# A decoder block in float32: reordering weight pieces, one norm tile and the beta additions at the head of the feed-forward stage

## The edit

The fourth up piece and the fourth down piece change places in the order of loading and splitting: the up piece is now number 6 and the down piece number 7. On TensorE the transposes of the sixth norm tile, `norm(5)`, stand ahead of `up(0, 3)` and no longer behind it; ScalarE and VectorE evacuate that tile earlier in their orders too. `down(0, 0)` waits for the first three down pieces at its start and for the fourth only ahead of its seventh block. The wait of ScalarE for the last output projection, which frees the room of the fourth up piece, stands ahead of piece 6. On GpSimd the power for the eighth tile's norm goes between pieces 6 and 7, and of the eight additions of beta to x (128x512 each) two stay where all eight were; the other six stand one by one behind the powers of the results.

```diff
--- before.py
+++ after.py
@@ -55,7 +55,7 @@
 C_KV, C_Q = 0, 1
 EARLY = {name: n for n, name in enumerate(
     ["lx5", "lx6", (1, C_KV), (1, C_Q), (1, C_Q + 1), (2, C_KV), (2, C_Q), (2, C_Q + 1), "lx7"])}
-FFN = ("ln0 ln1 lat00 lat01 up00 ln2 ln3 up01 latt0 ln4 up02 up03 ln5 lat10 lat11 ln6 ln7 latt1 "
+FFN = ("ln0 ln1 lat00 lat01 up00 ln2 ln3 up01 latt0 ln4 up02 ln5 up03 lat10 lat11 ln6 ln7 latt1 "
        "up10 up11 up12 up13 lat20 lat21 latt2 up20 up21 up22 up23 lat30 lat31")
 SELF_END = "kt0 kt1 q4 q5 q6 q7 lx0 lx1 lx2 lx3 lx4 ckv cq0 cq1"
 FIRST = ("*ln0 *ln1 *kv0 *ln2 *ln3 *kv1 *ln4 *ln5 *kv2 *ln6 *ln7 *kv3 "
@@ -283,8 +283,9 @@
             if stage_no < 3:
                 at, width = PIECES[n % 6]
                 return (w_hi, w_lo)[part][:, at:at + width], width
-            if 3 <= n < 7:
-                return (dn_hi, dn_lo)[part][:, (n - 3) * 1024:(n - 2) * 1024], 1024
+            if n in (3, 4, 5, 7):
+                down = min(n - 3, 3)
+                return (dn_hi, dn_lo)[part][:, down * 1024:(down + 1) * 1024], 1024
             up = min(n, 3)
             return (w_hi, w_lo)[part][:, up * 1024:(up + 1) * 1024], 1024
 
@@ -386,7 +387,7 @@
                 with sp.Fori(0, NG - 1) as turn:
                     load_attention_pieces(Place(2, half, turn),
                                           w_cross[bass.ds(turn + 1, 1)].rearrange("o p n -> (o p) n"), range(6), 1)
-                for n, source in enumerate((4, 5, 6, 0, 1, 2, 3, 7)):
+                for n, source in enumerate((4, 5, 6, 0, 1, 2, 7, 3)):
                     load_piece(Place(3, half), w_ffn[source], n)
                 sp.wait_ge(k_sum.sem, Place(3, half).at(k_sum, 0))
                 sp.dma_start(gamma, gamma_in.to_broadcast([P, D])).then_inc(gamma_ld.sem, 16)
@@ -767,7 +768,7 @@
                     if q == 0 and m in (0, 1, 2):
                         pieces_split(place, m)
                     elif q == 0:
-                        pieces_split(place, 7)
+                        pieces_split(place, 6)
                     tokens = slice(q * 256, (q + 1) * 256)
                     to = acc_bank(at, A3[half][f"up{q}{m}"])
                     for f in range(2):
@@ -799,10 +800,11 @@
 
                 def down(q, t):
                     i = 2 * q + t
-                    if i == 0:
-                        pieces_split(place, 6)
                     pe.wait_ge(y_free.sem, at(y_free, i - 1))
                     for f in range(INNER // P):
+                        if i == 0 and f in (0, 6):
+
+                            pieces_split(place, 5 if f == 0 else 7)
                         if t == 0 and f % 2 == 0:
                             pe.wait_ge(ht_hi_done.sem, at(ht_hi_done, 4 * q + f // 2 + 1))
                             pe.wait_ge(ht_lo_done.sem, at(ht_lo_done, 4 * q + f // 2 + 1))
@@ -856,8 +858,8 @@
                 output_half(3, 1)
                 norm(4)
                 up(0, 2)
+                norm(5)
                 up(0, 3)
-                norm(5)
                 latent(1)
                 down(0, 0)
                 norm(6)
@@ -1207,17 +1209,17 @@
                 split_piece(place, 5)
                 rectify(0, 1)
                 latent_hi(0)
+
+                act.wait_ge(y_rdy.sem, at(y_rdy, 0))
                 split_piece(place, 6)
-
-                act.wait_ge(y_rdy.sem, at(y_rdy, 0))
-                split_piece(place, 7)
                 norm_hi(4)
                 hidden_hi(0, 0)
                 hidden_hi(0, 1)
                 rectify(0, 2)
+                norm_hi(5)
+                split_piece(place, 7)
                 hidden_hi(0, 2)
                 rectify(0, 3)
-                norm_hi(5)
                 hidden_hi(0, 3)
                 norm_hi(6)
                 norm_hi(7)
@@ -1692,10 +1694,10 @@
                 hidden_lo(0, 0)
                 hidden_lo(0, 1)
                 square(0, 2)
+                norm_lo(5)
                 hidden_lo(0, 2)
                 norm(6)
                 square(0, 3)
-                norm_lo(5)
                 hidden_lo(0, 3)
                 norm(7)
                 latent(1)
@@ -1910,8 +1912,8 @@
                 split_piece(place, 5)
                 layernorm_rstd(at, 0, 6)
                 split_piece(place, 6)
+                layernorm_rstd(at, 0, 7)
                 split_piece(place, 7)
-                layernorm_rstd(at, 0, 7)
                 def beta_added(i):
                     pool.wait_ge(ln_xn.sem, at(ln_xn, i + 1))
                     nc.gpsimd.tensor_tensor(x[:, i, :], x[:, i, :], beta[:], ALU.add).then_inc(xb_done.sem, 1)
@@ -1920,16 +1922,19 @@
                     pool.wait_ge(y_ve.sem, at(y_ve, i + 1))
                     rsqrt(yrs[:, i % 2:i % 2 + 1], yve[:, i % 2:i % 2 + 1], 1).then_inc(y_rs.sem, 1)
 
-                for i in range(NT):
-                    beta_added(i)
+                beta_added(0)
+                beta_added(1)
                 for i in range(4):
                     result_rsqrt(i)
+                    beta_added(i + 2)
                 if half == 0:
                     later = Place(1, 1)
                     layernorm_rstd(later.at, 0, 0)
                     layernorm_rstd(later.at, 0, 1)
                 result_rsqrt(4)
+                beta_added(6)
                 result_rsqrt(5)
+                beta_added(7)
                 if half == 0:
                     for n in range(3):
                         split_piece(later, n)
```

## What the kernel has to compute

```
x = x + self_attention(layernorm(x))              # 32 heads of 16, 8 key heads, causal
x = x + cross_attention(layernorm(x), ctx)        # 32 heads of 128, 8 key heads, RMS-normed q and k
x = x + ffn(layernorm(x))

def ffn(h):
    route  = sum(top_2(h @ gate_w))               # 8 gate logits
    shared = relu(h @ up_w)**2 @ down_w           # up 512x1024, down 1024x512
    routed = (((h @ fc1_w) @ expert_w) * route) @ fc2_w
    return layernorm(shared + routed) * gamma + beta
```

## Baseline

| | |
|---|---|
| median of 3 runs | 1681.53 us (1680.64 to 1682.7) |
| the profiled execution | 1682.23 us, span 1680.5 us |
| TensorE (PE) busy | 1616.6 us, 96% of the span |
| VectorE (DVE) busy | 1110.1 us, 66% |
| ScalarE (ACT) busy | 751.1 us, 45% |
| GpSimd (POOL) busy | 626.1 us, 37% |
| chain that ended last | PE 89%, DVE 6%, ACT 2%, issue 2% |

### Profiler output for the unedited kernel

The page is one execution under the profiler, slowest core; times in us unless marked ns, Lnnn a source line. Parts: engine busy times, 40 slices in busy tenths (PEclk is TensorE's granted clock), DMA queues, the critical chain, the costliest instruction groups (busy, mean ns, idle before and its releaser), DMA issues.

```text
span 1680.5 us, 41393 instructions
## 1 busy us (share of the span) xinstructions
PE 1616.6 (96%) x17048; PEld 1323.6 (79%) x17048; DVE 1110.1 (66%) x1985; ACT 751.1 (45%) x1402; POOL 626.1 (37%) x515
## 2 busy tenths in 40 slices
PE   5899999999999999989988999999999999999898
PEld 5556788888888888878865578888888888887797
DVE  4477767676666776784544868676675766768743
ACT  2575535354454444431225745455353553544221
POOL 3484423334243342570124834243232342434500
PEclk9999999999999999999999999999999999999999
DMA  4210112021020120121112102021020110201100
GB/s 168 64 44 2 33 34 63 0 62 44 19 62 6 56 61 8 52 82 42 48 63 63 33 1 65 2 63 31 31 62 0 62 44 19 69 12 57 34 19 26
DMA packets 26254, 71.59 MB, mean 43 GB/s; under 512 B 3136, under 2 KB 3392, under 8 KB 26176
## 3 DMA queue, kind: packets, MB, share of 16 engines
q1 hardware_dynamic: 26176, 70.48, 13.5%
HBM read 66.27 MB, written 4.19 MB: 42 GB/s over the span
## 4 chain that ended last, share of the span: by engine, by line
PE 89%; DVE 6%; ACT 2%; issue 2%; POOL 1%; DMA 1%; POOLq 0%; SPq 0%; DVEq 0%; ACTq 0%
PE acc L431 14%; PE acc L432 13%; PE acc L433 13%; PE y L431 10%; PE y L433 10%; PE y L432 10%; PE quad L709 5%; PE quad L738 4%; PE y L475 2%; PE y L722 2%; PE quad L622 2%; PE quad L637 1%; PE acc L449 1%; DVE xn_lo L1254 1%; DVE kv L1415 1%
## 5 line engine op out<-in xcount | busy, mean ns | idle before, releaser
L1760 POOL TENSOR_TENSOR qkrs<-qkve,mhalf 128x10 f32<-128x10 f32 x64 | 125.0, 1952 | 326.3 <-DVE qkve L1407 326.3
L431 PE MATMUL acc<-w_hi,xn_hi 128*128 128x512 f32 (+1 forms) x576 | 227.8, 396 | 11.2 <-DVE xn_lo L1254 11.2
L431 PE MATMUL y<-w_hi 128*128 128x512 f32 x576 | 231.4, 402 | 3.5 <-DVE w_lo L1254 1.9
L432 PE MATMUL y<-w_lo,w_hi 128*128 128x512 f32 x576 | 224.6, 390 | 0.0
L433 PE MATMUL y<-w_hi,w_lo 128*128 128x512 f32 x576 | 224.5, 390 | 0.0
L432 PE MATMUL acc<-w_lo,xn_hi 128*128 128x512 f32 (+1 forms) x576 | 221.3, 384 | 0.0
L433 PE MATMUL acc<-w_hi,xn_lo 128*128 128x512 f32 (+1 forms) x576 | 219.5, 381 | 0.0
L1756 POOL TENSOR_TENSOR w_lo<-stage,w_hi 128x1024 fp32r<-128x1024 f32 (+1 forms) x88 | 171.8, 1961 | 83.0 <-ACT w_hi L897 78.9
L1330 DVE TENSOR_TENSOR x<-y,x 128x512 f32<-128x512 f32 x128 | 88.3, 690 | 141.7 <-PE y L433 141.7
L1401 DVE TENSOR_REDUCE qkss<-kspace 128x4 f32<-128x512 f32 x128 | 87.3, 682 | 109.8 <-ACT kspace L936 109.1
L431 PE MATMUL acc<-w_hi,cx_hi 128*128 128x256 f32 x512 | 149.7, 292 | 1.7 <-DVE xn_lo L1254 1.7
(11 more groups left out here) (140 smaller groups left out, 3741.6 us busy)
## 6 DMA issues: line engine op xcount, KB each, us to landing
stage<-in_w_cross SPq DMA_DIRECT2D x64, 512.0 KB, 3.7
stage<-in_w_cross SPq DMA_DIRECT2D x32, 256.0 KB, 2.8
stage<-in_w_ffn SPq DMA_DIRECT2D x16, 512.0 KB, 3.6
x<-in_x SPq DMA_DIRECT2D x8, 512.0 KB, 4.0
stage<-in_w_self SPq DMA_DIRECT2D x8, 512.0 KB, 4.5
kt<-in_ctx SPq DMA_DIRECT2D x16, 256.0 KB, 3.0
out_x<-x SPq DMA_DIRECT2D x16, 256.0 KB, 2.0
stage<-in_w_self SPq DMA_DIRECT2D x4, 256.0 KB, 4.0
```

The source lines that it names most:

```text
L431: nc.tensor.matmul(target, l_hi, r_hi, start=first, stop=False)
L432: nc.tensor.matmul(target, l_hi, r_lo, start=False, stop=False)
L1760: return nc.gpsimd.tensor_tensor(target, source, mhalf[:, 0:width], ALU.pow)
```

## Timing with the edit

The edit hardly moved the run time (-0.35%).

The changed kernel takes 1676.35 us (1673.81 to 1678.98, 7 runs) against 1681.73 us before (1680.64 to 1682.96, 7 runs): ratio 0.9965, 95% interval 0.9954 to 0.9977. It is faster, by 5.4 us, and its median lies 0.85 us above the range that was given. The profiled run is the quickest of the seven, 1673.81 us.

What follows compares the result with a forecast made beforehand. TensorE was taken to bound the kernel, idling unfed in both heads: 1681.5 - 7.7 (idle) - 3.4 (clock) = 1670.4 us, with some tenths of new waits 1671 us; 8 times in 10 between 1668.5 and 1675.5.

Steps and rivals of the forecast that it cites:

- the earlier weight piece: Each half's head: splitting the fourth up piece one place earlier attacks TensorE's 1.34 us wait for GpSimd's low part.
- Idle time in the heads: Both halves' heads: TensorE's 4.27 us of idle each falls to an estimated 0.4 us, 7.7 us less in all.
- TensorE does not wait for results there: Where VectorE finishes results beside the six later beta additions: their slowing does not hold up TensorE, so no cost.
- a rival outcome: Six later beta additions slow VectorE 1.06 us each, 12.7 us in both halves: 1686.5 us; slower by over 0.2%: 0.03.
- some tenths of new waits: Allowance for new waits, place not named, taking the sum from 1670.4 to 1671 us.
- 3.4 us of clock: Behind the long idle in both heads: the granted clock no longer falls, gaining 1.64 + 1.75 = 3.4 us.
- The beta additions were credited with relief: Heads: scattering them frees VectorE, where one squaring beside the eight additions takes 1.75 us against 0.69 later.

Runs made afterwards that it cites:

- the reordering alone: The changed kernel with all eight beta additions put back in one block behind the splits: 1672.39 us, ratio 0.9939 to the kernel before.

## Review

### Why the prediction had the direction and the main mechanism, and missed the size

Forecast were 1671 us and a range of 1668.5 to 1675.5; measured were 1676.35 us against 1681.73 before, and 1674.68 against 1682.69 in a second set of runs. The direction was right; the forecast gain was 10.7 us where the sets measured 5.4 and 8.0 us.

**The main cause.** The sixth norm tile was transposed behind the fourth up projection, and its low part stood in VectorE's order behind that projection's squaring, so that TensorE idled 2.51 us for it in each half. The trace of the kernel before has the subtraction that makes this low part behind that squaring of 1.75 us, and TensorE goes on right behind it, at 743.53 us:

```profile
742.79 0.68 DVE L1254 TENSOR_TENSOR xn_lo<-acc,xn_hi 128x512 fp32r<-128x512 f32 x1
```

Ahead of the projection the tile is evacuated while TensorE computes. The kernel before with this step alone took 1673.35 us against 1683.37 us, ratio 0.9938, and TensorE's waits fell from 58.2 to 51.2 us. With the weight pieces changed over as well, and beta left alone, they fell to 49.8 us and the ratio was 0.9939. The forecast credited the earlier weight piece with the 1.34 us that TensorE waited for it in each half. Changed over alone, the pieces took only 2.1 us off all waits: 0.37 us was left of the 1.34 us, and the wait for the norm tile grew from 2.51 to 2.69 us.

**Idle time in the heads: right.** The forecast took off 2 x (4.27 - 0.4) = 7.7 us. Measured were 0.34 us left in each head where 0.4 us was estimated, so 2 x (4.27 - 0.34) = 7.9 us; with beta as before the waits over the whole span fell by 8.4 us.

**"TensorE does not wait for results there": wrong.** This is the step that failed. The forecast saw that a beta addition slows VectorE, priced it at 1.06 us for each of the six tiles as a rival outcome, held that unlikely, and left room for only "some tenths of new waits" in its sum; 3.4 us came. TensorE does not wait for the result, but for the next thing in VectorE's order: behind the results of tiles 3 and 5 stands the low part of the transposed latent, whose PSUM bank the second up projection of the next chunk needs. An addition beside the result's last step makes that step 1.36 us in place of 0.75 us, and TensorE waits 0.93 us in place of 0.32 us. Over the kernel the wait for that low part rose from 0.3 to 3.7 us. Shown: with the same additions two by two behind the powers of results 0, 2 and 4, none beside results 1, 3 and 5, it was 0.3 us again and the kernel took 1671.82 us, 2.9 us under the changed kernel beside it; with all eight back in one block, 1672.39 us. In both comparisons the slowest of the five runs was quicker than the quickest of the changed kernel beside them. The rival's 12.7 us was too much, as only the additions beside results 3 and 5 are waited for.

**3.4 us of clock: about half of it.** The falls in the heads went, in both traces of the changed kernel. But the clock falls in other places from run to run. The trace of before has five falls (two in the heads), those of the changed kernel four and five, one and two of them in places where the trace of before has none close by. Over all runs with a record, the mean clock was 0.9951 for the changed kernel (12 runs) and 0.9940 for the kernel before (32 runs): 0.0011 x 1680 = 1.8 us, an estimate with some 1.4 us of uncertainty from the scatter of the runs. The other kernels without falls in the heads show how open it is: with the reordering alone the mean was 0.0002 below that of the kernel before beside it, with the norm tile alone 0.0021 above. Nor does the long gap bring a fall each time: with the pieces alone changed over, 2.69 us of idle had one behind it in the first head and none in the second.

**The sum with what was measured.** In the first set 1681.7 - 8.4 + 3.4 - 1.8 = 1674.9 us, where 1676.35 us was measured; in the second, from 1682.7 us, 1675.9 us, where it was 1674.68 us. The sum is 1.5 us short of one and 1.2 us over the other, both within what the same kernel shows between its runs (1673.81 to 1678.98 us). Without the scattered additions it would be 1671.5 us, near the forecast.

**At an equal clock.** Over the 82 runs with a clock on record, a run was shorter by 1.4 us for each 0.001 of its mean clock (a fit within each kernel and set; an estimate). Brought to one clock by this, the gains over the kernel before are 9.9 us for the reordering alone (8.4 us less waiting), 9.8 us for the changed kernel with no addition beside results 1, 3 and 5 (8.9), 5.1 us for the changed kernel (4.8), 6.9 us for the norm tile alone (7.0), 1.9 us for the pieces alone (2.1) and 1.4 us for the scattered additions alone (1.6). Gains and waits agree to within 0.3 us for the last four kernels and 1.5 and 0.9 us for the first two, and the scattered additions cost the changed kernel 4.8 us, more than the 2.3 us between the medians.

**The beta additions were credited with relief that was not needed.** Scattered in the kernel before they do shorten the heads (TensorE's waits for norm tiles 19.9 to 15.8 us, ratio 0.9988), since VectorE's squaring there takes 0.68 us and no longer 1.75 us. But the early norm tile takes the same wait away, and the two gains do not add up.

The slowing itself agrees with the Trainium skill, "SBUF — State Buffer", section "Who interferes with whom": a VectorE instruction with two SBUF inputs contends with a GpSimd instruction that reads SBUF, one with at most one such input outside the two-port modes does not. The traces agree: beside an addition the last steps of the results, with both inputs in SBUF, went from 0.75 to 1.36 and 1.72 us, while the subtraction that reads PSUM at 742.79 us, in the middle of the eight additions, took the 0.68 us that it takes elsewhere.

### What to carry to other kernels

An addition moved off a busy stretch lands beside something else: look at what stands next in the order of the engine that it slows, not only at whether the slowed result is waited for. When two parts of a change attack the same wait, price each with the other in place; here the norm tile alone removed 7.0 of the 8.4 us of waiting, and the scattered additions took 2 to 3 us back by the medians, 4.8 us at an equal clock. Ending a long TensorE gap gave back its idle time in every kernel here, and the clock behind it only in part.

### What the runs showed of the hardware

A fall of the granted clock had one size: (1 - clock) x length, added up over stretches of 2 us, came to 1.70 to 1.72 us in each one that lies whole within a trace, whether the kernel before, the changed one or one of the experiments. Seven of the eight traces have one more at their very end, cut off by it, with 0.01 to 1.3 us lost.

Where it comes is not fixed by the program: two executions of the changed kernel had four and five falls. At 171 to 177 us all kernels run the same instructions. In the kernel with the reordering alone the clock fell there, and in the second trace of the changed kernel it did not (each line: the stretch, its length, busy time and instructions of TensorE, of its weight loads, of VectorE, ScalarE and GpSimd, then the clock, the DMA share and GB/s):

```profile
171.00:173.00 2.00, 0.64 (x5) 0.42 (x4) 1.17 (x3) 1.67 (x4) 0.23 (x1) 1.00 0.00 0
173.00:175.00 2.00, 1.66 (x9) 1.66 (x10) 1.11 (x3) 0.09 (x1) 1.73 (x1) 0.66 0.00 0
175.00:177.00 2.00, 2.00 (x11) 2.00 (x11) 1.97 (x5) 0.00 (x0) 0.00 (x0) 0.50 0.00 0
```

```profile
171.00:173.00 2.00, 0.92 (x7) 0.47 (x5) 0.89 (x3) 1.67 (x4) 0.00 (x0) 1.00 0.00 0
173.00:175.00 2.00, 1.38 (x11) 1.39 (x12) 1.16 (x2) 0.37 (x1) 1.95 (x1) 1.00 0.00 0
175.00:177.00 2.00, 2.00 (x17) 1.96 (x16) 1.92 (x4) 0.20 (x1) 0.01 (x1) 1.00 0.03 8
```

TensorE idles 1.7 us within the first two stretches in both. A second such place lies near 997 us, where both traces of the changed kernel have a fall behind waits of 0.8 and 0.9 us and the trace of before, with the same waits, has none. The Trainium skill, "TensorE: Matmul & The Clock Gate", section "What's actually happening", says that the number of matmuls that run slow at a kernel's start varies between runs of the same kernel. No run here shows that for the start; what varied here between runs of one kernel was the place and number of the later falls, and the cost of each did not.
